# A mixture-of-experts block on one core: small VectorE operations moved, a table reading dropped, a separate buffer for one store

### Which function is being tuned?

```python
def _prune(x, thresh):
    amax = jnp.max(jnp.abs(x), axis=(2, 3), keepdims=True)
    return jnp.where(amax < thresh, jnp.zeros_like(x), x)
# convolution block on _ln_c(x), x normalised over channels
h = depthwise_3x3(x) + dw_b
h = relu(bn1(h)); h = _prune(h, 4.0)
h = pointwise(h) + pw_b
h = relu(bn2(h)); h = _prune(h, 0.001)
x = x + h
# experts, on t = tokens of x normalised over channels
top_vals, top_idx = top_k(t @ wg, 2)
top_w = softmax(top_vals)
out = sum over the two experts e of top_w * ((silu(t @ w0[e]) * (t @ w1[e])) @ wo[e])
x = x + out
```

### What does the change do?

It does three things. In the image loop, the three small operations of the inverse deviation (`rstd1`, for image s) stand between the maximum, the comparison and the addition of `prune2` (image s-2), instead of ahead of and between the taps. On SyncE, the second reading of the same table entries, ahead of the loads of slots 8 to 11, is gone. And the store of the next-to-last group takes its data from a buffer of its own, in memory that held fetched rows, so that its first chunk waits for the sums over those rows and no longer for the store before; its semaphore changes with it.

```diff
+        ob_last = rows[:, :, :, :, :].rearrange("p k t c n -> p (k t c n)")[:, MAIN_ROWS:MAIN_ROWS + GROUP * MAIN_ROWS]
...
             def store(m):
                 sp.wait_ge(o_done, m * 3 + 3)
-                sp.dma_start(ov[:, bass.ds(m * GROUP, GROUP), 0:MAIN_ROWS], ob).then_inc(stored, 16)
+                sp.dma_start(ov[:, bass.ds(m * GROUP, GROUP), 0:MAIN_ROWS],
+                             ob_last.rearrange("p (i n) -> p i n", i=GROUP) if isinstance(m, int) and m == GROUPS - 2 else ob
+                             ).then_inc(last_stored if isinstance(m, int) and m == GROUPS - 2 else stored, 16)
...
             sp.wait_ge(pad_done, 16 * EXPERTS)
             sp.wait_ge(spare_done, 16)
-            at = load_table(mybir.EngineType.SP, 0, 0, False)
             for u in range(EARLY, SLOTS):
                 load(u, 0, u, False, at)
...
-            sp.wait_ge(stored, 16 * (GROUPS - 1))
-            sp.wait_ge(last_stored, 16 * 4)
+            sp.wait_ge(stored, 16 * (GROUPS - 2))
+            sp.wait_ge(last_stored, 16 * 5)
...
-                if pruned_at:
-                    for k in range(3):
+                for k in range(3):
+                    if pruned_at:
                         prune2(*pruned_at, k)
-                for k in range(1, max(REST_TAPS[0], 4)):
-                    if rstd_at and k < 4:
-                        rstd1(*rstd_at, k - 1)
-                    if taps_at and k < REST_TAPS[0]:
+                    if rstd_at:
+                        rstd1(*rstd_at, k)
+                if taps_at:
+                    for k in range(1, REST_TAPS[0]):
                         conv_tap(*taps_at, 0, k)
...
             def add_chunk(m, c, loop):
 
+                own = not loop and m == GROUPS - 2
                 dve.wait_ge(yT_done, m * 3 + (c + 1))
-                if c == 0 and (loop or m >= 1):
+                if own and c == 0:
+                    dve.wait_ge(ysum_done, m * 2 + 2)
+                if c == 0 and (loop or m >= 1) and not own:
                     dve.wait_ge(stored, m * 16)
...
+                if own:
+                    to = ob_last[:, c * 512:(c + 1) * 512]
```

More of the change, by code:

```diff
@@ L998, in _ @@
             QUARTER, SKIP = MAIN_ROWS // 3, PIXELS - 2 * MAIN_ROWS // 3
+            of_two = lambda ap: ap.rearrange("p (i n) -> p i n", i=GROUP)
             def add_chunk(m, c, loop):
+                own = not loop and m == GROUPS - 2
                 dve.wait_ge(yT_done, m * 3 + (c + 1))
-                if c == 0 and (loop or m >= 1):
+                if own and c == 0:
+                    dve.wait_ge(ysum_done, m * 2 + 2)
+                if c == 0 and (loop or m >= 1) and not own:
                     dve.wait_ge(stored, m * 16)
@@ L1009, in add_chunk @@
                 to, of = oflat[:, at:at + n], groupP
+                if own:
+                    to = ob_last[:, c * 512:(c + 1) * 512]
                 if c == 1:
                     cells = lambda ap: ap.rearrange("p (i n) -> p i n", i=GROUP)[:, :, 0:QUARTER]
-                    here, to, of = cells(here), cells(to), of.rearrange("p (i n) -> p i n", i=GROUP)
+                    here, of = cells(here), of.rearrange("p (i n) -> p i n", i=GROUP)
+                    to = of_two(to) if own else cells(to)
                 v.tensor_tensor(to, of, here, ALU.add).then_inc(o_done, 1)
```

### What did one profiled run look like?

The page is one execution under the profiler, slowest core; times in us unless marked ns, Lnnn a source line. Parts: engine busy times, 40 slices in busy tenths (PEclk is TensorE's granted clock), DMA queues, the critical chain, the costliest instruction groups (busy, mean ns, idle before and its releaser), DMA issues.

```text
span 603.5 us, 14225 instructions
## 1 busy us (share of the span) xinstructions
PE 552.3 (92%) x4113; PEld 470.9 (78%) x4114; DVE 480.4 (80%) x1725; ACT 379.1 (63%) x1047; POOL 423.7 (70%) x443
## 2 busy tenths in 40 slices
PE   8899998989898988767979999999999999999993
PEld 6556555555555555557979999999999999999992
DVE  4589999999999999967657777778787878787784
ACT  3266666666666665441757777777777777777761
POOL 4006777777777777777777777777777777777774
PEclk8999999999999998889999999999999999999998
DMA  6799111111111111111964433363737474655576
GB/s 162 206 310 342 57 49 55 53 49 53 52 49 53 49 53 53 50 54 56 234 152 106 107 106 105 102 212 107 245 112 241 120 229 124 192 165 162 170 276 201
DMA packets 50935, 79.60 MB, mean 132 GB/s; under 512 B 13424, under 2 KB 34928, under 8 KB 50768
## 3 DMA queue, kind: packets, MB, share of 16 engines
q1 hardware_dynamic: 34192, 50.33, 28.7%
q0 software_dynamic: 13504, 27.88, 13.8%
q10 hardware_dynamic: 3200, 0.92, 0.6%
HBM read 40.69 MB, written 38.41 MB: 131 GB/s over the span
## 4 chain that ended last, share of the span: by engine, by line
PE 56%; DVE 27%; issue 8%; ACT 3%; DMA 2%; DVEq 1%; POOL 1%; SPq 1%; POOLq 0%
PE pair L1253 26%; PE pair L1263 16%; DVE acc_x L740 7%; PE pair L1134 4%; PE pair L1246 4%; ACT h L555 3%; DVE mk L757 3%; PE pair L1125 3%; DVE idx L787 2%; DVE mk L747 2%; DVE xpad L724 2%; DVE top L783 1%; PE pair L1226 1%; DVE acc_x L764 1%; DMA sent<-rest_rows,rest_slot 1%
## 5 line engine op out<-in xcount | busy, mean ns | idle before, releaser
L490 POOL DMA_INDIRECT sent<-rows,slot x192 | 190.4, 991 | 98.1 <-issue 54.6
L506 POOL DMA_INDIRECT result<-yb,acc_x x154 | 152.3, 989 | 50.6 <-issue 43.4
L1253 PE MATMUL pair<-xT_hi,wup_hi 128*128 128x256 f32 x452 | 136.7, 302 | 0.0
L1047 DVE TENSOR_TENSOR acc_x<-xpad,pair 128x512 f32<-128x512 f32 x113 | 77.6, 686 | 64.6 <-ACT xpad L659 64.4
L1253 PE MATMUL pair<-xT_hi,wup_lo 128*128 128x256 f32 x452 | 127.7, 282 | 0.0
L1253 PE MATMUL pair<-xT_lo,wup_hi 128*128 128x256 f32 x452 | 127.6, 282 | 0.0
L1125 PE MATMUL pair<-xpad,tap_diag 128*128 128x392 f32 x320 | 115.1, 507 | 11.2 <-DVE xpad L724 11.2
L1263 PE MATMUL pair<-wo_sb,acc_x 128*128 x904 | 119.0, 274 | 0.1
L1263 PEld LDWEIGHTS pair<-wo_sb,acc_x 128*128 128x128 f32 x904 | 110.3, 191 | 0.3 <-issue 0.3
L1040 DVE TENSOR_TENSOR wup_lo<-w,wup_hi 128x128 fp32r<-128x128 f32 x452 | 102.0, 287 | 4.1 <-ACT wup_hi L643 3.7
L1125 PEld LDWEIGHTS pair<-xpad,tap_diag 128*128 128x128 f32 x320 | 59.1, 192 | 57.9 <-DVE xpad L724 20.2
(11 more groups left out here) (195 smaller groups left out, 824.4 us busy)
## 6 DMA issues: line engine op xcount, KB each, us to landing
rows<-result SPq DMA_DIRECT2D x14, 768.0 KB
acc_x<-sent SPq DMA_DIRECT2D x77, 130.0 KB
xres<-in_x SPq DMA_DIRECT2D x16, 392.0 KB, 3.8
padrow<-sent SPq DMA_DIRECT2D x36, 130.0 KB, 2.1
out_x<-h SPq DMA_DIRECT2D x6, 768.0 KB
w<-in_L_ffn_w SPq DMA_DIRECT2D x2, 2048.0 KB, 12.2
sent<-rows,slot POOLq DMA_INDIRECT x192
result<-yb,acc_x POOLq DMA_INDIRECT x154
```

The costliest lines, as they stand in the source:

```text
L490: g.indirect_dma_start(out=sent, out_offset=bass.IndirectOffsetOnAxis(ap=to[:, t, c:c + 1], axis=0), in_=from_[:, t, c, :], in_offset=None ...
L506: g.indirect_dma_start(out=result, out_offset=bass.IndirectOffsetOnAxis(ap=xd[v][:, h, P + 1:P + 2].bitcast(I32), axis=0), in_=yb[v][:, h, ...
L1047: v.tensor_tensor(hh[:, (u - 1) % 2, :], sg[:, (u - 1) % 2, :], upP[(u - 1) % 2][:, 1, :], ALU.mult).then_inc(h_done, 1)
L1253: ins = t_.matmul(upP[k][:, c // 2, c % 2 * PAIR:(c % 2 + 1) * PAIR], wp[:, k, chunk], xp[:, k, :, :].rearrange("p h n -> p (h n)"), start ...
```

### How long did it take before?

| | |
|---|---|
| time, median of 3 runs | 602.3 us (602.23 to 603.25) |
| profiled execution, its own time | 605.33 us |
| profiled execution, span | 603.5 us |
| PE busy | 552.3 us, 92% |
| DVE busy | 480.4 us, 80% |
| ACT busy | 379.1 us, 63% |
| POOL busy | 423.7 us, 70% |
| chain that ended last, by engine | PE 56%, DVE 27%, issue 8%, ACT 3%, DMA 2% |

### Faster or slower?

Run time stayed within half a per cent, down by 0.31%.

The changed kernel takes 602.36 us (median of 21 executions) where the kernel before takes 603.62 us in the executions alternated with it. The ratio is 0.9969, with a 95% interval of 0.9954 to 0.9984: 1.9 us less, between 1.0 and 2.8. (The quotient of the two medians is 0.9979, inside that interval.) The forecast of 601.4 us against 602.3, a ratio of 0.9985, had the direction and a range that holds the time, but only about half of the gain.

What follows compares the result with a forecast made beforehand. The prediction took waits before the expert stage's loads, then mostly TensorE, and VectorE in the image loop as limits. Only the reading counted, the other parts 0: 602.3 - 0.9 = 601.4 us, range 600.4 to 602.6.

Steps and rivals of the forecast that it cites:

- The reading of the table: Start of the expert stage: without SyncE's second reading, 0.80 us, the wait shortens by 0.8 to 1.0 us; end keeps -0.9 us.
- TensorE's wait of 3.4 us in front of slot 8: Start of the expert stage: TensorE stands still 3.4 us until the first load of slots 8 to 11 lands.
- The new order of the small operations: Image loop on VectorE: nearly free among the taps, filling gaps in the second maximum's steps; 0, give or take 0.1 us a step.
- The feared stall: Image loop: ScalarE's estimate comes after the maximum, VectorE stalls some 0.25 us in each of 16 steps; about 605.4 us; slower 0.09.
- The separate buffer: Last pairs: the next-to-last store's addition at 588.17 shows no idle time before it, so the separate buffer gives 0.

### Why the direction was right and the size half

The change made the kernel 1.9 us faster (ratio 0.9969, 0.9954 to 0.9984). The cause is two waits that it took away: one reading of a table in front of four loads, which every profiled execution with that reading shows, and a wait for a store near the end, which only some executions pay. The third part, the new order of the small operations, gave nothing. The three parts timed alone multiply to 0.9983 x 0.9979 x 1.0014 = 0.9976, inside the interval of the whole.

The forecast of 0.9 us less had the first of the two waits and put the second at 0; that is why it had the direction and half of the size. That its range, 600.4 to 602.6 us, holds the measured 602.36 owes something to luck: it was worked out from 602.3 us for the kernel before, which took 603.62 alongside the changed one. The measured ratio on 602.3 gives 600.4, at the lower end. And a time within 0.2% was held likelier (0.56) than a faster one (0.35); measured were 0.31% less, between 0.16 and 0.46.

- **The reading of the table, forecast at 0.9 us: right.** With it alone taken out, the ratio was 0.9983 (0.9966 to 1.0000), about 1.0 us, and the loads came 0.16 instead of 0.99 us after the transfer they wait for. With three more readings beside it, each of 0.74 to 0.80 us, the ratio was 1.0046 (1.0018 to 1.0074), 2.8 us more, or 0.9 us each (0.4 to 1.5). So no slack on the path from there to the end was seen, though a part of it is not excluded. The Trainium skill, DMA: Bandwidth & Descriptors, section Latency and other measured facts, gives a `tensor_load`, which is what the reading is in the program, a floor of about 600 ns; the 0.74 to 0.80 us here lie above it and agree.

- **TensorE's wait of 3.4 us in front of slot 8, which the forecast took as the room for the gain: enough, but not a fixed size.** In the other profiled executions with one reading in place that wait was between 1.1 and 3.4 us, and 0.4 us with the reading alone taken out. Room for 0.85 us was there in each, but 3.4 us was at the upper end.

- **The new order of the small operations, forecast at 0: right.** Alone it gave 1.0014 (0.9992 to 1.0036). Among the taps the small operations had cost next to nothing, since three taps take 1.86 us to the next group with or without them; among maximum, comparison and addition it is the same. (The forecast read 0.65 us for each tap out of a row of 1.95 us for three; from start to start it is 0.62, which changes nothing in its sum.) The step from maximum to normalisation went from 6.72 to 6.76 us. The feared stall, VectorE waiting for ScalarE's estimate, did not come: the estimate was ready at 151.94 us (151.73 + 0.21), and the operation that needs it started at 152.06, right behind the maximum (151.17 + 0.97 = 152.14).

- **The separate buffer, forecast at 0 because the addition at 588.17 us showed no idle time: this step failed.** It read one execution as if it were all of them, and took a wait that did not show for one with room to spare. VectorE came to that addition late for its own reasons (a sum of 0.95 us just before), and the store had landed less than 1 us earlier. With the buffer alone the ratio was 0.9979 (0.9958 to 1.0001), about 1.3 us less. The mechanism is shown in one profiled execution of the kernel with only the reading taken out: SyncE issued the fetch of the last image from 579.34 us, ahead of ScalarE's store, the store was issued at 579.89, landed near 588.7, and the addition stood 4.1 us. Which comes first differs from execution to execution, as the fetches wait for scatters and the store for ScalarE's turn. With the store moved one pair later the ratio was 1.0056 (1.0021 to 1.0092), 3.4 us more, with 4.1 us of wait; so a late landing reaches the end. In the changed kernel's own profile the order was the bad one (fetches from 580.48, store at 580.55), and the addition at 585.44 went ahead while 0.18 MB of the store were still moving.

- **How often the store comes late** can be told roughly from the seven profiled executions in which it stands at its usual place in ScalarE's program. In four it was issued 0.7 to 1.3 us ahead of the fetches, and its last packets moved 0.4 to 1.0 us before the addition. In three the fetches came first, by 0.07 to 0.55 us: in one of them the addition waited 4.1 us, and in the two with the separate buffer it would have waited at least 1.9 and 1.4 us for the last packets. Over seven that is 1.1 us as a mean, an estimate from few executions, which fits the measured 1.3.

- What stays open is the exact share of the two: the intervals of the parts, 0 to 2.0 us less for the reading, 2.5 us less to 0.1 more for the buffer, are as wide as the parts. That both are there rests on the traces and on the two versions that made them larger (three more readings, the store one pair later), whose intervals exclude 1. Nor is the store the only cause of long executions. The kernel before took 605.33 us in its profiled execution without any wait for the store: the clock cost 1.4 us early on, and the last transfer ahead of the loads took 6.37 us, where the other profiles that end on it show 4.2 to 5.3.

- The difference between the two profiled spans, 3.3 us, was no measure of the change: 1.4 us of it arose between 10 and 25 us, where both kernels run the same TensorE instructions, at a granted clock of 0.50 in one and 1.00 in the other from 12 to 14 us.

### What carries over to other kernels?

A row without idle time says that a wait was not the last to end in that execution, not that it is free: work out the margin, that is when the awaited transfer landed against when the engine arrived, and ask which orders of issue could turn it round. Where, as here, a buffer that is needed again is stored on one queue while large fetches are issued on another, a second buffer can remove a cost that only some executions pay; one profile may not show it, so compare several, and the timed ratio. A wait of 0.8 us that is paid every time, in series between the last transfer and the loads that TensorE waits for, is worth taking out: here about 0.9 us for each such reading came out at the end.

### What did the runs show of the hardware?

A store of 0.79 MB on ScalarE's queue, issued 0.55 us after SyncE began fetching, moved nothing from 580 to 583 us, while SyncE's queue moved 0.67 MB, and landed 8.8 us after its issue; issued ahead of the fetches it had landed within 4.7 us (583.47 to 588.17). Over all eight profiles, the last of the store's packets moved at most 4.3 us after its issue in the four where it came first, and 6.3 to 8.8 us after in the four where it came second. The Trainium skill, DMA: Bandwidth & Descriptors, section Issuing engines are not separate DMA queues, says that transfers started by different engines run on the same 16 DMA engines and interleave with each other. That they share the engines agrees with this trace; in these three microseconds the two did not interleave (from 584 to 588 us they did), and when the store landed went with the order of issue.

The granted clock of TensorE at 12 to 14 us was 0.50 (its lower level, 1.2 GHz) in one execution and 1.00 in another with the same instructions up to there, after 1.00 in the first 10 us of both; the centring matmuls of image 1 took 2.91 us and 1.54 us.
